# A mixture's front: router scores with tokens as rows, shared units placed later, one of them in the tail

### Which function is being tuned?

```python
h = _rmsnorm(x, ln2_w)
t = h.reshape(-1, H)                        # T = 896, H = 512
router_scores = jax.nn.sigmoid(t @ Wr)      # E = 32 experts
_, idx = jax.lax.top_k(router_scores + expert_bias[None, :], TOPK)   # TOPK = 8
w = jnp.take_along_axis(router_scores, idx, axis=1)
w = w / jnp.sum(w, axis=-1, keepdims=True)
wfull = jnp.zeros((T, E), jnp.float32).at[jnp.arange(T)[:, None], idx].set(w)
g = jnp.einsum('th,ehi->tei', t, Wg)        # I = 256
u = jnp.einsum('th,ehi->tei', t, Wu)
act = jax.nn.silu(g) * u
moe = jnp.einsum('tei,te,eih->th', act, wfull, Wd)
shared = jax.nn.silu(t @ Wsg) * (t @ Wsu) @ Wsd
return resid + (moe + shared).reshape(B, S, H)
```

### What was edited?

The router's scores are computed tile by tile with the turned tokens as the stationary operand, so that they come out with tokens as rows, without a copy and a second turn; the products of a tile stand behind the turns of the next tile. FRONT goes from 5 to 4. Of the shared units that stay in the front, one gate-and-up stands before the counting products instead of two, and the others are placed behind later small products. The vector and scalar engines' orders follow. The loads of the second sums go from the scalar engine's queue to SP's.

```diff
-FRONT = 5
+FRONT = 4
...
         def _(sp):
...
             load_even(sp, 0, y, early_in)
+            load_even(sp, 1, x2, late_in)
...
         def _(act):
...
-            for t in range(NH):
-                act.wait_ge(sc_done, t + 1)
-                act.activation(scT[:, t * HT:(t + 1) * HT], ps_r[t][0:E_MOE, 0:HT], ACT.Copy).then_inc(scT_done, 1)
-            act.wait_ge(sct_done, 1)
-            act.activation(score[:, :, :], g.bank[6][:, 0:NT * E_MOE].rearrange("p (b e) -> p b e", b=NT),
+            act.wait_ge(sc_done, NT)
+            act.activation(score[:, :, :], ps_s[:, 0:NT * E_MOE].rearrange("p (b e) -> p b e", b=NT),
                            ACT.Sigmoid).then_inc(sig_done, 1)
...
             silu_of(0)
             silu_of(1)
             collect_a(0)
+            weigh_blocks(0)
+            weigh_blocks(1)
             silu_of(2)
             collect_a(1)
-            silu_of(3)
-            collect_a(2)
-            weigh_blocks(0)
-            weigh_blocks(1)
-            silu_of(4)
             for b in range(2, NT):
                 weigh_blocks(b)
...
-            collect_a(3)
+            collect_a(2)
             act.wait_ge(tabs_done, 4)
             act.wait_ge(list_done, NT)
             slot = upper_slot(0)
             copy_upper_gate(0, slot)
-            collect_a(4)
             copy_upper_down(0, slot)
             slot = upper_slot(1)
             copy_upper_gate(1, slot)
+            silu_of(3)
             collect_rows(0)
             collect_rows(1)
+            collect_a(3)
             copy_upper_down(1, slot)
...
             silu_of(unit_of(FRONT))
-            collect_a(unit_of(FRONT))
-            silu_of(unit_of(FRONT + 1))
-            act.wait_ge(odd_done, NT)
-            load_even(act, 1, x2, late_in)
-            collect_a(unit_of(FRONT + 1))
+            for b in range(FRONT, NT):
+                if b + 1 < NT:
+                    silu_of(unit_of(b + 1))
+                collect_a(unit_of(b))
...
         def _(dve):
...
             choose()
             prod_shared(0)
             count_blocks()
+            places()
             prod_shared(1)
+            for b in range(3):
+                rows_of(b)
+            prod_shared(2)
+            for b in range(3, NT):
+                rows_of(b)
             add_shared(0)
-            places()
-            prod_shared(2)
-            rows_of(0)
-            rows_of(1)
-            prod_shared(3)
-            for b in range(2, NT):
-                rows_of(b)
             indices()
             add_shared(1)
-            prod_shared(4)
+            prod_shared(3)
             add_shared(2)
             add_shared(3)
-            add_shared(4)
...
             collect_y(NBLK - 1)
+            prod_shared(4)
             prod_shared(5)
+            add_shared(4)
             prod_shared(6)
             add_shared(5)
             for b in range(6):
                 add_first(b)
...
         def _(pe):
...
-            for b in range(NT):
+            def turn_y(b):
                 pe.wait_ge(y_done, b + 1)
                 if b >= 4:
                     pe.wait_ge(hT_done, b - 3)
                 for k in range(KC):
                     t = pe.transpose(ps_n[b % 4][:, tile(k)], y[:, b, tile(k)], g.const("ident"))
                 t.then_inc(tr_done, 1)
-            pe.wait_ge(wr_in, 16)
-            for t in range(NH):
-                pe.wait_ge(hT_done, tiles_of(t))
+
+            def scores(b):
+                pe.wait_ge(hT_done, b + 1)
                 for k in range(KC):
-                    o = pe.matmul(ps_r[t][0:E_MOE, 0:HT], wr[:, k, :], hT[:, k, t * HT:(t + 1) * HT],
+                    o = pe.matmul(ps_s[:, b * E_MOE:(b + 1) * E_MOE], hT[:, k, tile(b)], wr[:, k, :],
                                   start=(k == 0), stop=(k == KC - 1))
                 o.then_inc(sc_done, 1)
+
+            turn_y(0)
+            pe.wait_ge(wr_in, 16)
             for b in range(NT):
-                pe.wait_ge(scT_done, 1 if b < HT // P else 2)
-                t = pe.transpose(g.bank[6][:, b * E_MOE:(b + 1) * E_MOE], scT[:, tile(b)],
-                                 g.const("ident")[0:E_MOE, 0:E_MOE])
-            t.then_inc(sct_done, 1)
+                if b + 1 < NT:
+                    turn_y(b + 1)
+                scores(b)
             pe.wait_ge(shared_in, 16)
             shared_up(0)
-            shared_up(1)
...
             o.then_inc(pos_done, 1)
-            shared_down(0)
-            shared_up(2)
             pe.wait_ge(nb_step, 4)
...
             pe.matmul(ps_rank, steps[:, 0:E_MOE], used16[:, :], start=True, stop=True).then_inc(start_done, 1)
-            shared_down(1)
+            shared_up(1)
...
             pe.matmul(ps_used, ones[0:E_MOE, 0:2], ranked[:, :], start=True, stop=True).then_inc(tab_mm, 1)
-            shared_up(3)
-            shared_down(2)
+            shared_down(0)
+            shared_up(2)
             lists(0)
             lists(1)
-            shared_up(4)
+            shared_down(1)
             for b in range(2, NT):
                 lists(b)
-            shared_down(3)
-            shared_down(4)
+            shared_down(2)
+            shared_up(3)
...
             turn_rows(0)
             turn_rows(1)
+            shared_down(3)
```

More of the change, by code:

```diff
@@ L1914, in moe @@
         front_at = (nc.sbuf_base + 31) // 32 * 32
-        scT = sb("scT", [E_MOE, T])
         score = sb("score", [P, NT, E_MOE])
@@ L1920, in moe @@
         key = sb("key", [P, NT, E_MOE])
-        sb("spare_words", [P, 32])
+        sb("spare_words", [P, T + 32])
         after_scores = (nc.sbuf_base + 31) // 32 * 32
@@ L1978, in moe @@
         aT = sb("aT", [P, 2, NC, P])
-        ps_n, ps_r = g.bank[0:4], g.bank[4:6]
+        ps_n, ps_s = g.bank[0:4], g.bank[6]
         ps_gu, ps_a, ps_d, ps_t = g.bank[0:2], g.bank[2], g.bank[3:5], g.bank[5:7]
@@ L2007, in moe @@
             "zero", "c16", "aggr", "sq", "ms", "rrms", "y", "tr", "hT", "x"))
-        (sc_done, scT_done, sct_done, sig_done, step, pos_done, nb_step, start_done, key_step, etab_done,
+        (sc_done, sig_done, step, pos_done, nb_step, start_done, key_step, etab_done,
          or_done, list_done, idx_done) = map(sem, (
-             "sc", "scT", "sct", "sig", "step", "pos", "nb_step", "start", "key_step", "etab", "or",
+             "sc", "sig", "step", "pos", "nb_step", "start", "key_step", "etab", "or",
              "list", "idx"))
```

### What does the profiler show before the change?

The page is one execution under the profiler, slowest core; times in us unless marked ns, Lnnn a source line. Parts: engine busy times, 40 slices in busy tenths (PEclk is TensorE's granted clock), DMA queues, the critical chain, the costliest instruction groups (busy, mean ns, idle before and its releaser), DMA issues. The chain is left out here.

```text
span 2292.5 us, 40418 instructions
## 1 busy us (share of the span) xinstructions
PE 2129.5 (93%) x14879; PEld 1542.9 (67%) x14879; DVE 1309.8 (57%) x2393; ACT 926.9 (40%) x1673; POOL 990.1 (43%) x858
## 2 busy tenths in 40 slices
PE   7989999788999998889999999788989999989999
PEld 7658877577888887643333333276767777758888
DVE  4753677647787878553333333587862666653333
ACT  2432322345454544236666666225543332232221
POOL 2524565456666655216666665354533101002221
PEclk9999999899999999999999999998999999989999
DMA  3011100221111110376666766530021001001110
GB/s 131 35 60 46 38 33 7 73 65 60 56 56 60 56 56 28 117 285 174 130 161 143 199 144 141 121 95 36 2 79 46 28 15 56 1 28 56 55 55 32
DMA packets 55246, 175.50 MB, mean 77 GB/s; under 512 B 8100, under 2 KB 8356, under 8 KB 49700
## 3 DMA queue, kind: packets, MB, share of 16 engines
q1 hardware_dynamic: 34996, 128.56, 16.3%
q0 software_dynamic: 17280, 38.94, 9.2%
q10 hardware_dynamic: 2784, 5.51, 0.7%
HBM read 158.69 MB, written 33.16 MB: 84 GB/s over the span
## 5 line engine op out<-in xcount | busy, mean ns | idle before, releaser
L2447 PE MATMUL bank<-m_ring,m_bT 128*64 x576 | 262.6, 598 | 0.9 <-issue 0.7
L2449 PE MATMUL bank<-m_upper,m_bT 128*64 128x512 f32 x576 | 262.6, 598 | 0.0
L2370 DVE SCALAR_TENSOR_TENSOR m_prod<-bank,m_slot_rows,m_silu 64x256 f32<-64x256 f32 x144 | 69.6, 483 | 263.3 <-ACT m_silu L2121 260.7
L2447 PEld LDWEIGHTS bank<-m_ring,m_bT 128*64 128x64 f32 x576 | 72.9, 136 | 136.4 <-issue 136.4
L2093 POOL DMA_INDIRECT m_sum<-m_yb,m_idx x72 | 102.8, 1428 | 129.6 <-DVE m_yb L2381 120.8
L1083 ACT ACTIVATE y_att_p_rows<-bank,y_att_n_top 112x375 f32<-112x375 f32 x128 | 71.6, 572 | 181.4 <-DVE y_att_n_top L1129 181.4
L2173 ACT ACTIVATE m_upper<-m_ring 128x1024 f32 x144 | 143.4, 1047 | 2.2 <-issue 2.0
L2475 PE MATMUL bank<-m_ring,m_aT 128*64 x288 | 135.4, 592 | 0.7 <-DVE m_aT L2387 0.7
L2477 PE MATMUL bank<-m_upper,m_aT 128*64 128x512 f32 x288 | 135.4, 592 | 0.0
L333 PE MATMUL bank<-f_lead_hi,f_w_hi 128*128 128x448 f32 x288 | 111.6, 388 | 13.6 <-POOL f_w_lo L1601 4.2
L2179 ACT ACTIVATE m_upper<-m_ring 128x1024 f32 x72 | 76.1, 1057 | 99.7 <-PE bank L2477 99.7
(11 more groups left out here) (484 smaller groups left out, 6228.8 us busy)
## 6 DMA issues: line engine op xcount, KB each, us to landing
m_ring<-in_m_w SPq DMA_DIRECT2D x32, 1536.0 KB
f_lead_raw<-in_f_wq SPq DMA_DIRECT2D x64, 256.0 KB, 2.6
z_raw<-in_z_w SPq DMA_DIRECT2D x7, 1536.0 KB, 6.5
f_att_wo_raw<-in_f_wo SPq DMA_DIRECT2D x16, 512.0 KB, 4.4
m_sum<-m_slot_rows SPq DMA_DIRECT2D x4, 2048.0 KB, 17.2
x_c_raw<-in_ctxT SPq DMA_DIRECT2D x8, 752.0 KB, 10.3
y_c_raw<-in_ctxT SPq DMA_DIRECT2D x8, 752.0 KB, 9.9
a_raw<-in_a_wqk SPq DMA_DIRECT2D x8, 256.0 KB, 2.8
```

Source lines behind the costliest of these rows:

```text
L2447: pe.matmul(ps_gu[u % 2][0:HP, :], bT[:, n % 2, k, 0:HP], ring[:, bass.ds(slot + at, D)], start=(k == 0), stop=(k == KC - 1))
L2449: o = pe.matmul(ps_gu[u % 2][HP:P, :], bT[:, n % 2, k, HP:P], upper[:, n % 2, at:at + D], start=(k == 0), stop=(k == KC - 1))
```

### How fast was the old version?

| what | value |
|---|---|
| time, median of 3 runs | 2292.34 us (2287.67 to 2297.75) |
| profiled execution: time, span | 2294.26 us, 2292.5 us |
| granted TensorE clock, mean | 0.974 |
| PE busy | 2129.5 us (93%) |
| DVE busy | 1309.8 us (57%) |
| ACT busy | 926.9 us (40%) |
| front of the mixture: first product to first block | 962.81 to 1021.33 |
| last block's end to the last statistics | about 1466.5 to 1493.2 |

### What was predicted before the run?

The tensor engine's order was taken to set the front's time. The front gains 7.8 us, the tail loses 4.6, the blocks don't change: net 3.2 us faster, 2289 us, range 2283 to 2295.

### Did it help?

New time over old: 1.0023, so close to no change.

The changed kernel takes 2299.27 us (median of 22 runs, 2294.4 to 2304.71); the kernel before, in the runs taken beside it, 2293.77 us (22 runs, 2287.67 to 2299.98). The ratio is 1.0023 with a 95% interval of 1.0013 to 1.0033: 5.5 us slower by the medians, where 3.2 us faster was forecast. The change is within 0.5% of the kernel before, which the prediction had given 0.88, but on the other side, and 2299.27 lies above the range of 2283 to 2295.

What follows compares the result with a forecast made beforehand.

Steps and rivals of the forecast that it cites:

- Scores 2 us earlier: In the front, 28 short score products of about 0.2 us, about 5.6 us, replace 6.20 us of products; sigmoid 2 us earlier.
- One shared gate and up ahead of counting, 3.57 us: In the front, one shared unit's gate and up (3.57 us) precedes counting instead of two; counting starts about 978.6, 4.5 us earlier.
- The order behind counting: Shared pieces of 3.6 and 2.9 us leave the chain; lists end about 1002.4, first block starts near 1013.5, 7.8 us gained.
- the way to a slower kernel: First block held by scalar copies, expert weights or gathered rows; front gains only 3 us, tail pays 6.4: 2295.7 us.
- The tail, 4.6 us: Tail gets the unit back, 6.4 us, but the vector engine's 1.84 us wait for loaded sums vanishes; loses 4.6 us.
- The blocks don't change: Blocks between front and tail are bound by the tensor engine and keep their time.
- the unit's departure shortens the front: In the front, two more shared pieces, 3.6 and 2.9 us, leave the chain ahead of the first block.

### Why was the prediction wrong?

**The main cause.** The front, from the first turn (a 128x128 transpose on the tensor engine) to the first block, gained 0.4 us instead of 7.8, because the tensor engine ran at a granted clock of 0.50 (1.2 GHz) from the first turn until 23 us later, through all score products and most of the gate and up products of the first shared unit (the expert that all tokens share, for one tile); the tail's cost of 4.3 us then stood alone. Shown directly: four wide products added ahead of the turns, in time in which the engine only waited, keep the clock at 1.00 through the same instructions. The first block then starts 50.75 us after the first turn instead of 58.09, and the kernel takes 0.9981 (0.9966 to 0.9995) of the time before instead of 1.0023 (1.0013 to 1.0033). The Trainium skill, page "TensorE: Matmul & The Clock Gate", section "Part 1: The HAM clock gate (the "warmup" mystery)", says that the array is throttled by default and that activity releases it. The traces agree as to the release, and add that being busy in the profile isn't enough: the engine was busy 17.52 of 18 us at 0.50.

**Scores 2 us earlier: this step failed.** The prediction gave 28 short products about 0.2 us each, 5.6 us in all. A product is two records of the profile, each with its load of a 128-wide tile, and the step from one record to the next is 0.10 us at full clock and 0.196 us at half. So 5.6 us is about right at 1.00 (5.9 us with the four added products, 6.6 us with all turns ahead of all score products) and half of the 11.3 us that were paid at 0.50. The prediction never asked at which clock the stretch would run. The trace of before already showed the clock at 0.50 in the turns. There it came back to 1.00 while 28 turns ran back to back, about 6 us after the first of them, and products 448 columns wide followed. It came back within the turns also when the changed kernel did all its turns first (4.0 us after the first). In the changed kernel turns alternate with products of 32 columns, and the clock returned only 5.6 us after the last of those, within the wide shared products. Why the alternation doesn't bring the clock back stays open. The turns themselves cost the same before and after (6.2 us at 0.50). The scores ended 4.2 us later than before, and the sigmoid's result was used 3.5 us later, not 2 earlier.

**One shared gate and up ahead of counting, 3.57 us: it took 6.50.** It was priced from half of a row of before at full clock. It ran mostly at half. The products that count the tokens of each expert started 3.5 us later than before, instead of 4.5 earlier. These two steps are 8.0 us of the forecast's counting point (15.8 us after the first turn forecast, 23.84 measured, 14.04 with the clock held up).

**The order behind counting: right in size, in part by luck.** Between counting and the first block the change needs 34.25 us (58.09 - 23.84) where the kernel before needs 38.21, and the forecast's 34.9 (1013.5 - 978.6) was close: 22.5 to the end of the products that build the lists of places and 11.8 behind it, for a forecast of 23.8 and 11.1. But the forecast was made for counting that starts early, and there the size doesn't hold reliably. With the clock held up through the scores the same part took 36.71 us, and with the scores in their old form 37.59. In both the tensor engine waited 1.69 us for the vector engine (1.04 in the changed kernel) and the clock fell to 0.50 within that wait, so that the next shared gate and up took 5.1 us. With all turns first it took 33.32. So when the kernel with the added products meets the forecast's 50.7 with its 50.75, two errors of 1.8 us cancel. That the copies on the scalar engine or missing weights would hold the first block, named as the way to a slower kernel, wasn't it: the last products ahead of the block waited 0.52 us at most. With the scores put back to their old form and the new order kept, the first block came at 55.05 and the time was 1.0010 (0.9994 to 1.0026) of before.

**The tail, 4.6 us: right, 4.3 measured** (26.65 to 30.93): the vector engine's sums slipped by 6.2 us for a forecast of 6.4, and the wait of 1.84 us for the loaded sums was gone as forecast. **The blocks don't change: right** (445.18 to 445.78). That the unit's departure shortens the front was taken for granted. Moved to the tail alone, with the old order and old scores, it freed 1.8 us in the front and cost 4.7 in the tail, and the kernel took 1.0017 (1.0000 to 1.0033) of the time before: the clock stayed at 0.50 for 20 us around the lists and into the first block instead of 7, and the tensor engine waited 2.19 us for the gathered rows.

The sum by the traces: front -0.43, blocks +0.60, tail +4.28, in all +4.45 us, against +5.5 by the medians. The new scores alone, in the old kernel, cost 1.0033 (1.0019 to 1.0047). The remaining microsecond is less than what single traces differ by where the programs are the same: the first turn starts between 960.25 and 966.18 us in the eight traces. Not shown is whether the change would gain over the kernel before if both had the full clock, since the four products were not added to the kernel before; by an estimate from the rows 2.6 of their 4.3 us would come there too, from the turns.

### What carries over to other kernels?

Before a run of small products is priced from rows, look up the granted clock of the rows and ask what the engine will have done just before in the new order: where wide products at full clock give way to loads of full tiles for a few columns, these and what follows can be left at the low clock. Wide work of little use of its own (a shared unit, or products into a bank that nobody reads) placed into a wait ahead of such a stretch may pay more than reordering the stretch. And filler work that looks movable may be what holds the clock up: here the move of one unit alone freed 1.8 us where its own length was forecast at 6.4.

### What did the runs show of the hardware that was not expected?

- A load of a 128 x 128 fp32 tile depends on the granted clock: 192 ns at 1.00 and 333 ns at 0.50 in the records, and 0.10 against 0.196 us from one record of a short product to the next.
- Turns alone brought the clock back: before, only turns had run since the idle time (962.81 to 968.97) when it returned to 1.00 at about 968.9, and with all turns first it returned at about 970.2 after a first turn at 966.18, a full microsecond before the turns ended. The Trainium skill, page "TensorE: Matmul & The Clock Gate", section "Part 4: PE-mode transpose", says that the full clock doesn't engage for transpose mode, beside times for bf16. The traces here, with fp32 transposes, disagree, and the measurement decides.
- Behind those turns the records of 32 columns ran at 1.00 for nearly 6 us, and then, at about 977.0, the clock fell, although the engine was busy throughout (6.00 of 6.00 us).
